# Turning the rows' numbers by a DMA instead of TensorE, with a folded variance sum and a moved wait of GpSimd's gathers

**Profiler page.** One profiled execution on the slowest core, in us unless ns is written; L12 is line 12 of the kernel. 1 busy time (PEld: TensorE's weight loads), 2 busy tenths in 40 slices (PEclk: granted clock), 3 DMA queues, 4 the chain that ended last, 5 costly groups with the idle time before them and its releaser, 6 DMA issues.

```text
span 1157.6 us, 14923 instructions
## 1 busy us (share of the span) xinstructions
PE 1137.3 (98%) x5036; PEld 925.2 (80%) x5036; DVE 933.6 (81%) x1752; ACT 676.0 (58%) x970; POOL 238.0 (21%) x268
## 2 busy tenths in 40 slices
PE   5999999999999999999999999999999999999998
PEld 4667888888888888888888888888888888888886
DVE  6898978879698787969879697896969879697836
ACT  3647475574746557375574746557375574747553
POOL 3441222213122211212212122220212212022000
PEclk9999999999999999999999999999999999999999
DMA  9953262333425233352423425333352424425001
GB/s 327 352 180 72 84 178 82 123 76 119 125 82 164 75 110 102 91 162 82 130 69 128 117 82 164 88 112 88 101 152 82 137 65 134 111 82 158 13 1 73
DMA packets 115372, 135.23 MB, mean 117 GB/s; under 512 B 69824, under 2 KB 70208, under 8 KB 115200
## 3 DMA queue, kind: packets, MB, share of 16 engines
q1 hardware_dynamic: 99872, 83.32, 25.6%
q0 software_dynamic: 14336, 50.34, 13.7%
q10 hardware_dynamic: 1088, 0.62, 0.2%
HBM read 101.74 MB, written 16.78 MB: 102 GB/s over the span
## 4 chain that ended last, share of the span: by engine, by line
PE 86%; DVE 9%; ACT 2%; issue 1%; DMA 1%; POOL 1%; SPq 0%; DVEq 0%; POOLq 0%; ACTq 0%
PE pre L1243 13%; PE pre L1247 13%; PE pre L1250 13%; PE uy L1301 5%; PE uy L1302 5%; PE uy L1304 5%; PE uy L1314 4%; PE uy L1317 4%; PE pre L1283 4%; PE uy L1315 4%; PE pre L1282 4%; PE pre L1281 4%; PE turn L1222 3%; PE pre L1264 1%; DMA ug<-x_in 1%
## 5 line engine op out<-in xcount | busy, mean ns | idle before, releaser
L435 POOL TENSOR_TENSOR ra<-vea,half 128x1 f32<-128x1 f32 x64 | 48.3, 754 | 374.9 <-DVE vea L825 374.9
L594 ACT ACTIVATE hi_a<-xT,style 128x512 fp32r<-128x512 f32 x60 | 43.5, 725 | 133.2 <-DVE xT L925 133.2
L1301 PE MATMUL uy<-hi_c,w_hi_w 128*128 128x512 f32 x256 | 101.4, 396 | 0.0
L602 ACT ACTIVATE ug<-uy,cols,dcoef 128x512 f32<-128x512 f32 x56 | 43.5, 776 | 98.5 <-PE uy L1317 98.5
L1304 PE MATMUL uy<-lo_c,w_hi_w 128*128 128x512 f32 x256 | 100.3, 392 | 0.3 <-DVE lo_c L880 0.2
L1281 PE MATMUL pre<-hi_b,w_hi_x 128*128 128x512 f32 x256 | 99.9, 390 | 0.6 <-DVE w_lo_x L1054 0.6
L1302 PE MATMUL uy<-hi_c,w_lo_w 128*128 128x512 f32 x256 | 100.0, 391 | 0.0
L1283 PE MATMUL pre<-lo_b,w_hi_x 128*128 128x512 f32 x256 | 99.7, 389 | 0.0
L1282 PE MATMUL pre<-hi_b,w_lo_x 128*128 128x512 f32 x256 | 99.6, 389 | 0.0
L857 DVE TENSOR_TENSOR lo_a<-tmp_a,hi_a 128x512 fp32r<-128x512 f32 x64 | 44.2, 690 | 66.3 <-ACT hi_a L521 66.2
L417 POOL DMA_INDIRECT gb<-pw_table,pw_ids x63 | 71.0, 1127 | 125.3 <-DMA whole_b<-gb 108.8
(11 more groups left out here) (241 smaller groups left out, 2934.1 us busy)
## 6 DMA issues: line engine op xcount, KB each, us to landing
xT<-x_turned SPq DMA_DIRECT2D x64, 256.0 KB, 2.8
out_turned<-xT SPq DMA_DIRECT2D x64, 256.0 KB, 2.0
xt<-x_in SPq DMA_DIRECT2D x62, 256.0 KB, 2.6
sel_in<-sel_ids SPq DMA_DIRECT2D x16, 192.0 KB, 2.8
raw_s<-int_w SPq DMA_DIRECT2D x2, 512.0 KB, 11.0
raw_h<-int_w SPq DMA_DIRECT2D x1, 1024.0 KB, 23.3
early_hi_w<-mlp_w SPq DMA_DIRECT2D x1, 1024.0 KB, 19.0
raw_w<-mlp_w SPq DMA_DIRECT2D x1, 1024.0 KB, 21.3
```

Of the source, the lines that this page charges most:

```text
L1301: pe.matmul(bank, w_hi["w2"][:, c, cut], hi["c"][:, c, :], start=c == 0, stop=False)
```

**Timings so far.**

- median of 3 runs: 1160.05 us (1159.83 to 1163.53)
- the profiled execution's own time: 1159.39 us
- its span in the trace: 1157.6 us
- TensorE (PE) busy: 1137.3 us, 98%
- VectorE (DVE) busy: 933.6 us, 81%
- ScalarE (ACT) busy: 676.0 us, 58%
- GpSimd (POOL) busy: 238.0 us, 21%
- granted TensorE clock: 0.999 of full speed

**Computes.**

```python
h = _ln(x, pw_g[pathway_ids], pw_b[pathway_ids])
h = _ln(h, cp_g[compartment_ids], cp_b[compartment_ids])
t = _ln(x, tm_g[time_steps], tm_b[time_steps])
s = _ln(x, ms_g[scale_type], ms_b[scale_type])
m, n, r = (x + c[:, None, :] for c in batch_rows)   # one row per batch
cat = concatenate([w[0]*h, w[1]*t, w[2]*m, w[3]*n, w[4]*r, w[5]*s], -1)
u = silu(cat @ int_W1 + int_b1) @ int_W2 + int_b2
x1 = x + _ln(u, int_g, int_be)
y = clip(((x1 * styles) @ weight.T) * dcoefs + bias, -256, 256)
out = x1 + y
```

**Patch.** From group 2 on, VectorE writes the rows' numbers as 16-bit halves, a DMA transpose turns them, and ScalarE joins the halves; the four TensorE transposes of those groups go. `rows` and the tables grow from 96 to 128 partitions. The sum of squares is folded from 128 to 64 partitions, so that its high part and remainder lie in one operand of one matmul. GpSimd waits for the fourth h tile's transposing transfer before its next gathers, and the x statistics' `rstd_x(f)` comes behind three of them. Orders on ScalarE, VectorE and SyncE's queue change with it.

```diff
@@ bank_uses
         if i + 1 < GROUPS:
-            uses += [("rows", i + 1)] + [("gt", i + 1, c) for c in range(3)]
+            uses += [("gt", i + 1, c) for c in range(3)]
@@ build
-        rows = sb("rows", [TROWS, GROUP], F32R)
-        tab = {n: sb(f"tab_{n}", [TROWS, D], F32R) for n in "tsb"}
+        rows = sb("rows", [P, GROUP], F32R)
+        tab = {n: sb(f"tab_{n}", [P, D], F32R) for n in "tsb"}
...
+        numbers_apart, numbers_turned = sq12[:, 1, :].bitcast(U16), root[:].bitcast(U16)
@@ sync
+            def turn_rows(i):
+                sp.wait_ge(e_ready, (i + 1) * TPG)
+                sp.wait_ge(x1_raw, (i - 1) * C)
+                sp.dma_start_transpose(numbers_turned.rearrange("p (g k) -> p g k", k=P), numbers_apart).then_inc(rows_turned, 16)
...
                         load_xT(i + 1, 0)
+                        turn_rows(i + 1)
                         store(i - 1, 2)
                         load_xT(i + 1, 1)
...
-                    if i + 2 < GROUPS:
+                    if i == 0:
                         load_xt(f + 4)
...
                         turn_tile(f)
                         turn_tile(f + 1)
+                        if i + 2 < GROUPS:
+                            load_xt(f + 4)
                         turn_tile(f + 2)
@@ gpsimd
                 if more:
-                    rstd_x(f)
+                    pool.wait_ge(halves_turned[TPG - 1], 16 * i)
                     gather_gb(f)
                     gather_gb(f + 1)
                     gather_gc(f)
+                    rstd_x(f)
@@ scalar
+            def join_rows(i):
+                act.wait_ge(rows_turned, 16 * (i - 1))
+                src = numbers_turned[0:TROWS].rearrange("p (j s k) -> p j s k", j=TPG, s=2)
+                nc.scalar.activation(numbers_apart[0:TROWS].rearrange("p (j k s) -> p j s k", j=TPG, s=2), src, ACT.Copy).then_inc(rows_joined, 1)
...
             def split_sum(i):
-                act.wait_ge(sq_added, 3 * i + 3)
-                nc.scalar.activation(sum_r[:, 0, :], sq0[:], ACT.Copy).then_inc(sum_hi, 1)
+                act.wait_ge(sq_folded, i + 1)
+                nc.scalar.activation(sum_r[0:HALF, 0, :], sq0[0:HALF, :], ACT.Copy).then_inc(sum_hi, 1)
...
-                for o in range(C):
-                    hidden(i, o)
-                    if o < 3:
-                        add_be(i, o + 1)
+                hidden(i, 1)
+                add_be(i, 1)
+                hidden(i, 2)
+                if more:
+                    join_rows(n)
+                hidden(i, 3)
+                add_be(i, 2)
                 if more:
                     split_rows(n)
                 u_out(i, 0)
-                if more:
-                    split_t(n, 0)
-                    gate(n * TPG + 2)
+                add_be(i, 3)
                 u_out(i, 1)
                 if more:
+                    gate(n * TPG + 2)
+                    split_t(n, 0)
                     part_halves(n * TPG + 2)
+                u_out(i, 2)
+                if more:
                     split_t(n, 1)
-                u_out(i, 2)
@@ vector
+            def fold_sum(i):
+                dve.wait_ge(sq_added, 3 * i + 3)
+                nc.vector.tensor_tensor(sq0[0:HALF, :], sq0[0:HALF, :], sq0[HALF:P, :], ALU.add).then_inc(sq_folded, 1)
+                dve.wait_ge(sq_folded, i + 1)
...
-                nc.vector.tensor_tensor(sum_r[:, 1, :], sq0[:], sum_r[:, 0, :].bitcast(F32), ALU.subtract).then_inc(sum_lo, 1)
+                nc.vector.tensor_tensor(sum_r[HALF:P, 0, :], sq0[0:HALF, :], sum_r[0:HALF, 0, :].bitcast(F32), ALU.subtract).then_inc(sum_lo, 1)
...
                     first_norm(f + 1)
+                    x_moment(f + 2)
                     finish(i - 1, 1)
                     second_norm(f + 1)
-                    x_moment(f + 2)
-                    finish(i - 1, 2)
                     x_moment(f + 3)
                     expand_stat(f + 2)
-                    first_norm(f + 2)
                     expand_stat(f + 3)
+                    finish(i - 1, 2)
                     finish(i - 1, 3)
                 low_hid(i, 0)
                 low_hid(i, 1)
                 low_hid(i, 2)
+                low_hid(i, 3)
                 if more:
                     pick_rows(n)
-                low_hid(i, 3)
-                if more:
                     low_rows(n)
+                    first_norm(f + 2)
+                    make_t(n, 0)
                     second_norm(f + 2)
-                    make_t(n, 0)
                     low_t(n, 0)
@@ tensor
-                pe.matmul(bank, vmat[:, 0:1].to_broadcast([P, P]), sum_r[:, 0, :], start=True, stop=False)
-                pe.matmul(bank, vmat[:, 0:1].to_broadcast([P, P]), sum_r[:, 1, :], start=False, stop=True).then_inc(turn_filled, 1)
+                pe.matmul(bank, vmat[:, 0:1].to_broadcast([P, P]), sum_r[:, 0, :], start=True, stop=True).then_inc(turn_filled, 1)
...
-                if more:
-                    rows_in(n)
                 for o in range(C):
                     unit_u(i, o)
-                    if more and o < 3:
-                        gain("t", n, o)
+                    if more and o > 0:
+                        gain("t", n, o - 1)
```

More of the change, by code:

```diff
@@ L25 @@
 TROWS = 3 * QUAD
+HALF = P // 2
 EPS = 1e-5
@@ L118, in build @@
         b2_in, row_raw = ug[:, 2, :], ug[:, 3, 0:3 * C * QUAD]
-        tab_raw = {"t": tmp["b"][0:TROWS, 0, :], "s": tmp["b"][0:TROWS, 1, :]}
+        tab_raw = {"t": tmp["b"][:, 0, :], "s": tmp["b"][:, 1, :]}
         aff_raw, gc_stage = early_hi["l1"][:, 0:2, :], {1: early_hi["l1"][:, 2, :], 2: early_hi["l1"][:, 3, :]}
@@ L151, in build @@
         aw_max, aw_exp, aw_ready = sem("aw_max"), sem("aw_exp"), sem("aw_ready")
-        half_set, stat_set, vmat_set, vmat_ready = sem("half_set"), sem("stat_set"), sem("vmat_set"), sem("vmat_ready")
+        consts_set, vmat_set, vmat_ready = sem("consts_set"), sem("vmat_set"), sem("vmat_ready")
         tab_hi, tab_ready = {n: sem(f"tab_hi_{n}") for n in "ts"}, {n: sem(f"tab_ready_{n}") for n in "tsb"}
@@ L160, in build @@
             sem(n) for n in ("batch_copied", "bias_ready", "low_copied", "dsum_copied"))
-        style_ready, l1_sq, dco_in, dco_ready = (
-            sem(n) for n in ("style_ready", "l1_sq", "dco_in", "dco_ready"))
+        style_ready, l1_sq, dco_in = (sem(n) for n in ("style_ready", "l1_sq", "dco_in"))
         wr_scaled, wx_sum, w2_mean, b2_ready = (
@@ L174, in build @@
         halves_turned = [sem(f"halves_turned_{j}") for j in range(TPG)]
+        rows_turned, rows_joined = sem("rows_turned"), sem("rows_joined")
         v_done, rows_hi, rows_ready, b_used = sem("v_done"), sem("rows_hi"), sem("rows_ready"), sem("b_used")
-        sq_added, sum_hi, sum_lo, var_read, root_step, root_ready = (
-            sem(n) for n in ("sq_added", "sum_hi", "sum_lo", "var_read", "root_step", "root_ready"))
+        sq_added, sq_folded, sum_hi, sum_lo, var_read, root_ready = (
+            sem(n) for n in ("sq_added", "sq_folded", "sum_hi", "sum_lo", "var_read", "root_ready"))
         t_raw, t_hi, t_lo, t_used = sem("t_raw"), sem("t_hi"), sem("t_lo"), sem("t_used")
@@ L335, in _ @@
                 load_xT(0, c)
-            put("tab_s", tab_raw["s"], tab_src[1])
+            put("tab_s", tab_raw["s"][0:TROWS, :], tab_src[1])
             put_part("s", 5, 0)
@@ L384, in _ @@
                         turn_tile(f + 1)
-                    if i + 2 < GROUPS:
+                    if i == 0:
                         load_xt(f + 4)
-                    if i == 0:
                         turn_tile(f + 2)
@@ L405, in _ @@
         def _(pool):
-            nc.gpsimd.memset(half[:], -0.5).then_inc(half_set, 1)
-            pool.wait_ge(half_set, 1)
+            nc.gpsimd.memset(half[:], -0.5).then_inc(consts_set, 1)
+            pool.wait_ge(consts_set, 1)
+            nc.gpsimd.memset(tmp["b"][TROWS:P, 0:2, :], 0.0).then_inc(consts_set, 1)
+            pool.wait_ge(consts_set, 2)
             def gather_gb(t):
@@ L555, in split_rows @@
                 after(act, b_used, i)
-                nc.scalar.activation(rows[:], sel_in[:].bitcast(F32), ACT.Copy).then_inc(rows_hi, 1)
+                nc.scalar.activation(rows[0:TROWS, :], sel_in[:].bitcast(F32), ACT.Copy).then_inc(rows_hi, 1)
             def hidden(i, o):
@@ L607, in _ @@
             put("aw", soft[:, 0, :], aw.rearrange("(a k) -> a k", a=1).to_broadcast([P, 6]))
-            put("tab_t", tab_raw["t"], tab_src[0])
+            put("tab_t", tab_raw["t"][0:TROWS, :], tab_src[0])
             act.dma_start(raw_w["t"][:, 0, :], int_w1[D:D + P, :]).then_inc(w_loaded["t"][0], 16)
@@ L614, in _ @@
             nc.scalar.activation(vmat[:], tmp["a"][:, 0, 0:2], ACT.Copy).then_inc(vmat_ready, 1)
+            act.wait_ge(consts_set, 2)
+            nc.scalar.activation(rows[TROWS:P, :], tab_raw["t"][TROWS:P, :], ACT.Copy)
             act.wait_ge(aw_max, 1)
@@ L624, in _ @@
             table_high("s")
```

(70 more changed lines are left out.)

**Estimate beforehand.** The prediction took TensorE to bound the kernel away from its ends; 6.2 us for transposes and 3.6 for variance gave 1160.05 - 9.8 = 1150.3 us. With small stalls expected, it forecast 1150.8 us, range 1147.5 to 1157.5.

**After the run.** Faster: a run takes 1.2% less time than it did.

The changed kernel takes 1146.49 us (median of 4 runs, 1145.48 to 1147.15) against 1159.94 us before: 13.45 us less, a ratio of 0.9877 with a 95% interval of 0.9859 to 0.9896. The forecast was 1150.8 us in a range from 1147.5 to 1157.5; the kernel is faster than the range allowed, by 1.0 us.

What follows compares the result with a forecast made beforehand.

Steps and rivals of the forecast that it cites:

- A group is the sum of TensorE's matmuls: Away from the kernel's ends: TensorE is busy all 134.00 us of two groups, so only its work or stalls move the end.
- Four transposes: TensorE's queue, 14 of 16 groups: 0.67 us less one matmul's step of 0.23 saves 0.44 us per group, 6.2 in all.
- One variance matmul: TensorE's queue, 15 groups: one matmul instead of two, the second starting 0.24 us after the first, saves 3.6 us in all.
- Padding from 96 to 128 rows: Height of rows and tables in the table matmuls: claimed to change nothing that could be counted.
- the forecast's 9.8 us: Sum of the savings on TensorE's queue, transposes and variance matmul: 1160.05 - 9.8 = 1150.3 us.
- Stalls of 0.0 to 0.2 us a group: Rows' path: numbers land near 641, join runs 643.5 to 644.9, about 1 us left before gains; stalls 0.0 to 0.2 us.
- The way to the other side: SyncE's queue: rows' transfer 2 us late stalls TensorE in 14 groups, 28 us, about 1178 us; slower by over 0.3%: 0.09.

**Why the prediction was right in its mechanism and too small in its sum.**

The main cause of the 13.45 us is that TensorE's queue, which has no idle time in the middle of the kernel, lost 0.93 us of work per group (68.28 instead of 69.21 us), and it lost it in three places, each shown by undoing it alone: with the rows' numbers turned by TensorE again the kernel took 5.2 us more (0.43 us a group), with the variance as two matmuls again 4.0 us more (0.24), with the table matmuls (the eight gains and four offsets of a group) on 96 rows again 3.9 us more (0.22). These add up to 13.1 us and 0.89 us a group. With all three undone together, the new orders alone, the kernel took 1158.41 us, beside 1159.43 before, with 69.20 us a group. The 0.04 us a group that are left over have no run of their own; 0.03 us is what the first gain's step took more in the kernel before with the padding alone, where it stands one place earlier (0.26 us instead of 0.23).

- *A group is the sum of TensorE's matmuls, and only what leaves that queue counts.* Right. VectorE and ScalarE worked 13.5 and 18.2 us more, and TensorE stayed without idle time in the middle of the kernel.
- *Four transposes are worth 0.44 us a group, 6.2 us in all.* Right: 0.43 us a group when undone, 5.2 us in the median, 0.9 us less than 14 such groups make; that difference stays open.
- *One variance matmul is worth 0.24 us a group, 3.6 us in all.* Right: 0.24 us and 4.0 us.
- *"Padding from 96 to 128 rows changes nothing that I can count."* This is the step that failed. It was worth 0.22 us a group, 3.9 us when undone in the changed kernel and 2.3 us when added alone to the kernel before. The trace of before had it: its table matmuls' steps averaged 0.232 to 0.238 us by kind instead of 0.227, and the steps behind them were longer too. Twelve table matmuls a group, some 18 ns each with the matmuls behind them (0.22 / 12), were put at nothing. Added to the forecast's 9.8 us, the 3.9 us give 13.7 us, near what was measured.
- *Stalls of 0.0 to 0.2 us a group, from a tight path of the rows' numbers (expansion on VectorE, transfer, join on ScalarE, gain on TensorE).* The path kept time, and TensorE had no stall from it. On the clock of the kernel before (ScalarE takes up the last hidden chunk, the last quarter of the hidden sums, at 644.88 us there and at 639.08 us here), the last expansion ended near 638.8 us, 1.3 us later than forecast, and the transfer landed near 641.9 instead of 641. Even so the join ran from 643.4 to 644.8, against 643.5 to 644.9 forecast: it followed ScalarE's third chunk directly and waited for one transfer of 14. `rows` was complete 1.2 us before the first gain, against about 1 us forecast.
- *The way to the other side, a transfer 2 us late behind SyncE's stores and loads.* It did not happen: the slowest of 14 transfers took 3.3 us.

The Trainium skill, page "TensorEngine Tiling (Array Packing)", section "Key Properties", says that "Mode switching requires drain". The measured 0.02 us around a 96-row matmul points the same way, but whether 96 rows count as such a mode no run here shows, and the page gives no price. The Trainium skill, page "TensorE: Matmul & The Clock Gate", section "Why this matters for your kernels", says that a single matmul with 32 rows takes the same time as one with 128. This trace does not have 32 rows beside 128 in one place; at 96 rows in a full queue, a matmul and the three behind it took 0.93 us instead of 0.91, so here the shorter one is the dearer.

**What to carry to other kernels.**

Where one engine's queue has no idle time, count every step of it from start to start, small ones too: 18 ns in each of 12 matmuls were a quarter of this gain. Moving small work from that engine to a transfer and two engines with slack paid nearly in full here (0.43 of 0.44 us a group), since the new path ended before its consumer asked, which is read from the other engines' timeline. And undo each part of a change alone: here three edits on the full engine made the time, the rearranged orders without them moved it by nothing that the runs can tell from noise, and neither did taking the gathers' wait away.

**What the runs showed of the hardware that was not expected.**

A matmul over 96 partitions is slower in a full queue than one over 128 of which 32 hold zeros: with nothing else changed, a group with 12 such matmuls took 0.22 us more. About two thirds of the price (0.14 us) lie in the full-height matmuls behind it, whose steps go from 0.227 to as much as 0.237 us. Why is not shown. A transposing transfer of 128 x 1024 16-bit values was steady at 3.1 to 3.3 us in this place, between stores and loads of the same queue, while the transposing transfers into `whole_b`, which come after it in the same queue, took a median of 3.7 us where they had taken 3.2 before (400 to 1000 us), at no cost to TensorE. That the new transfer does this is not shown: without it the median was 3.2 us, but with it and the fold undone it was 3.2 us too.
